# Normalising probabilities on VectorE and adding the rotated query's parts on GpSimd, with another order of the last attention

## The edit

The multiplication by the reciprocals moves from GpSimd (four `tensor_scalar`) to VectorE (one `tensor_tensor` with a broadcast operand), behind the reciprocal. The addition of the two rotated parts moves from VectorE to GpSimd. The transposes, heads and outputs come one pass (two half-passes) later in every list, and the transpose stands behind the next query instead of ahead of it. The transposes use bank 4 alone, the routing uses bank 5, and the queries' waits for the routing's readers of bank 0 are gone. The routing starts two half-passes later with its steps spaced anew; a group's scatters start at its step 13 instead of 11, and one step more of the third group's (`scatter_steps` 4 instead of 5) is left for `head`.

```diff
     m.next_norm = Norm(nc, m, sig, rows=m.row7[:, :, 0:D])
     r, w7 = m.router, m.weights = Router(nc, io, m, sig), Weights(nc, io, m, sig)
     done = m.xfinal
-    bank = B[0]
+    bank = B[5]
     m.cleared = sig("rows_cleared", 16 * 8)
     qp, qs, qf, qa = [sig(n, 32) for n in ("q_heads", "q_sin", "q_cos", "q_rope")]
     qlat, qlh = sig("qkv", 32), sig("qkv_hi", 32)
...
     pv, oh, y = [sig(n, 32) for n in ("heads", "heads_hi", "heads_out")]
     m.heads_read = oh.at(32)
     m.queries_done, m.y_done = qlat.at(32), y.at(32)
+    m.scatter_steps = 4
 
     def routing(k):
 
-        g = (k - 24) // 16
-        return g, k - 23 - 16 * g
+        g = (k - 26) // 16
+        return g, k - 25 - 16 * g
 
     def sync():
         S = nc.sync
...
             T.wait_ge(*m.qcl_done.at(g // 2 + 1))
         if k:
             T.wait_ge(*qf.at(k))
-        if k >= 13:
-            g, ago = routing(2 * k - 1)
-            if ago == 4:
-                T.wait_ge(*r.ht32.at(g + 1))
-            if ago == 6:
-                T.wait_ge(*r.lo.at(g + 1))
-            if ago == 8:
-                T.wait_ge(*r.sl.at(g + 1))
         c = slice(p * 128, p * 128 + 128)
         mm3(T, B[0][:, 0:256], m.QWh[:, 2 * p, :], m.QWl[:, 2 * p, :], m.qch[:, w], m.qcl[:, w], True, True)
         mm3(T, B[0][:, 256:512], m.QSh[:, c], m.QSl[:, c], m.qch[:, w], m.qcl[:, w], True, True).then_inc(qp.sem, 1)
...
 
     def tensor_turn(k):
         T.wait_ge(*pn.at(k + 1))
-        if k >= 2:
-            T.wait_ge(*pt.at(k - 1))
+        if k >= 1:
+            T.wait_ge(*pt.at(k))
         for i in range(4):
-            r = T.transpose(B[4 + k % 2][:, i * 128:i * 128 + 128], m.p6n[k % 5][:, i, :], m.ident[:])
+            r = T.transpose(B[4][:, i * 128:i * 128 + 128], m.p6n[k % 5][:, i, :], m.ident[:])
         r.then_inc(tr.sem, 1)
 
     def tensor_out(k):
...
         i.then_inc(y.sem, 1)
 
     def tensor():
-        for k in range(72):
-            if 6 <= k < 70 and k % 2 == 0:
-                tensor_turn(k // 2 - 3)
+        for k in range(74):
             if 0 < k < 64 and k % 2 == 0:
                 tensor_query(k // 2)
+            if 8 <= k < 72 and k % 2 == 0:
+                tensor_turn(k // 2 - 4)
             if 3 <= k < 67 and k % 2:
                 tensor_score((k - 3) // 2)
-            if 7 <= k < 71 and k % 2:
-                tensor_out((k - 7) // 2)
-            if k >= 9 and k % 2:
-                tensor_y((k - 9) // 2)
-            if k >= 24:
+            if 9 <= k < 73 and k % 2:
+                tensor_out((k - 9) // 2)
+            if k >= 11 and k % 2:
+                tensor_y((k - 11) // 2)
+            if k >= 26:
                 g, ago = routing(k)
-                if ago in (4, 6, 8):
-                    T.wait_ge(*qf.at(min(k // 2 + 1, 32)))
-                if ago == 4:
+                if g == 0 and ago == 5:
+                    T.wait_ge(*m.joined.at(4))
+                if ago == 5:
                     r.tensor_turn(g, bank)
-                if ago == 6:
+                if ago == 7:
                     r.tensor_logits(g, bank)
-                if ago == 8:
+                if ago == 9:
                     r.tensor_count(g, bank)
 
     def scalar_query(q):
...
         a.then_inc(ex.sem, 1)
 
     def scalar():
-        for k in range(72):
-            if 6 <= k < 70 and k % 2 == 0:
-                q = k // 2 - 3
-                A.wait_ge(*tr.at(q + 1))
-                A.copy(m.pt6n[q % 3][:].rearrange("p s n -> p (s n)"), B[4 + q % 2][:]).then_inc(pt.sem, 1)
+        for k in range(74):
             if 3 <= k < 67:
                 scalar_exp((k - 3) // 2, (k - 3) % 2)
             if 0 < k < 64 and k % 2 == 0:
                 scalar_query(k // 2)
-            if 7 <= k < 71 and k % 2:
-                q = (k - 7) // 2
+            if 8 <= k < 72 and k % 2 == 0:
+                q = k // 2 - 4
+                A.wait_ge(*tr.at(q + 1))
+                A.copy(m.pt6n[q % 3][:].rearrange("p s n -> p (s n)"), B[4][:]).then_inc(pt.sem, 1)
+            if 9 <= k < 73 and k % 2:
+                q = (k - 9) // 2
                 A.wait_ge(*pv.at(q + 1))
                 A.copy(m.op6[q % 2][:], B[6][:, 0:256]).then_inc(oh.sem, 1)
-            if k >= 24:
+            if k >= 26:
                 g, ago = routing(k)
-                if ago == 4:
+                if ago == 6:
                     r.scalar_turned(g, bank)
-                if ago == 8:
+                if ago == 9:
                     r.scalar_exps(g)
-                if ago == 10:
+                if ago == 11:
                     r.scalar_high(g)
             if k in (12, 16, 20, 24):
                 w7.scalar_high(k // 4 - 3)
...
         V.wait_ge(*qp.at(q + 1))
         V.tensor_tensor(m.qs6[j][:], B[0][:, 256:512], m.sint[:], ALU.mult).then_inc(qs.sem, 1)
         V.tensor_tensor(rope, B[0][:, 0:256], m.cosa[:], ALU.mult).then_inc(qf.sem, 1)
-        V.wait_ge(*qf.at(q + 1))
-        V.tensor_tensor(rope, rope, m.qs6[j][:], ALU.add).then_inc(qa.sem, 1)
+
+    def gpsimd_query(q):
+        rope = m.Q6[q % 2][:, 0, :]
+        G.wait_ge(*qf.at(q + 1))
+        G.tensor_tensor(rope, rope, m.qs6[q % 2][:], ALU.add).then_inc(qa.sem, 1)
+
+    def vector_normed(q):
+        V.wait_ge(*ex.at(2 * q + 2))
+        V.reciprocal(m.ri6n[q % 5][:], m.su6n[q % 5][:]).then_inc(ri.sem, 1)
+        V.wait_ge(*ri.at(q + 1))
+        V.tensor_tensor(m.p6n[q % 5][:], m.p6n[q % 5][:],
+                        m.ri6n[q % 5][:].unsqueeze(2).to_broadcast([P, 4, 128]), ALU.mult).then_inc(pn.sem, 1)
 
     m.first_query = {"tensor": lambda: tensor_query(0), "scalar": lambda: scalar_query(0),
-                     "vector": lambda: vector_query(0)}
+                     "vector": lambda: vector_query(0), "gpsimd": lambda: gpsimd_query(0)}
 
     def vector_masked(q):
         V.wait_ge(*sc.at(q + 1))
...
             v.then_inc(mn.sem, 1)
 
     def vector():
-        for k in range(72):
+        for k in range(74):
             if k == 3:
                 m.vector_window()
                 V.wait_ge(*m.window.at(1))
-            if k >= 24:
-                g, ago = routing(k)
-                if ago == 7:
-                    r.vector_mask(g, bank)
-                if ago == 9:
-                    r.vector_slots(g, bank)
             if 5 <= k < 69 and k % 2:
-                q = (k - 5) // 2
-                V.wait_ge(*ex.at(2 * q + 2))
-                V.reciprocal(m.ri6n[q % 5][:], m.su6n[q % 5][:]).then_inc(ri.sem, 1)
+                vector_normed((k - 5) // 2)
             if 0 < k < 64 and k % 2 == 0:
                 vector_query(k // 2)
             if 3 <= k < 67 and k % 2:
                 vector_masked((k - 3) // 2)
-            if k >= 24:
+            if k >= 26:
                 g, ago = routing(k)
                 if ago == 1:
                     r.vector_stats(g, done)
-                if ago == 2:
+                if ago == 3:
                     r.norm.vector_apply(g)
-                if ago in (9, 11):
-                    r.vector_own(2 * g + (ago - 9) // 2)
-                if ago in (10, 12):
-                    r.vector_row_weights(2 * g + (ago - 10) // 2)
-                if ago == 14:
+                if ago == 8:
+                    r.vector_mask(g, bank)
+                if ago == 10:
+                    r.vector_slots(g, bank)
+                if ago in (11, 13):
+                    r.vector_own(2 * g + (ago - 11) // 2)
+                if ago in (12, 14):
+                    r.vector_row_weights(2 * g + (ago - 12) // 2)
+                if ago == 15:
+                    r.vector_low(g)
+                if ago == 16:
                     r.vector_weights(g)
-                if ago == 13:
-                    r.vector_low(g)
-            if k >= 9 and k % 2 and (k - 9) // 2 % 8 == 7:
-                g = (k - 9) // 16
+            if k >= 11 and k % 2 and (k - 11) // 2 % 8 == 7:
+                g = (k - 11) // 16
                 V.wait_ge(*y.at(8 * g + 8))
                 for h in range(2):
                     t = 2 * g + h
...
 
     def gpsimd():
         r.gpsimd_small()
-        for k in range(72):
-            if 5 <= k < 69 and k % 2:
-                q = (k - 5) // 2
-                G.wait_ge(*ri.at(q + 1))
-                for i in range(4):
-                    p = m.p6n[q % 5][:, i, :]
-                    a = G.tensor_scalar(p, p, m.ri6n[q % 5][:, i:i + 1], 1.0, ALU.mult, ALU.mult)
-                a.then_inc(pn.sem, 1)
+        for k in range(74):
+            if 0 < k < 64 and k % 2 == 0:
+                gpsimd_query(k // 2)
             if k in (13, 17, 21, 25):
                 w7.gpsimd_low(k // 4 - 3)
-            if k == 22:
+            if k == 24:
                 r.gpsimd_places()
-            if k >= 24:
+            if k >= 26:
                 g, ago = routing(k)
-                if ago == 1:
+                if ago == 2:
                     r.norm.gpsimd_rstd(g)
```

(12 more changed lines are left out.)

## What the kernel has to compute

```python
# block 7: attention, b=2, lq=512, lk=128, H=16, HD=128, R=64
kv_c = kv @ W_kvc
q_c = q @ W_dq
q_nope = (q_c @ W_uq).reshape(b, lq, H, HD).transpose(0, 2, 1, 3)
q_rope = _rope((q_c @ W_qr).reshape(b, lq, H, R).transpose(0, 2, 1, 3), lq)
k_nope = (kv_c @ W_uk).reshape(b, lk, H, HD)
v = (kv_c @ W_uv).reshape(b, lk, H, HD)
k_rope = _rope(kv_c @ W_kr, lk)
scores = (einsum('bhqd,bkhd->bhqk', q_nope, k_nope) + einsum('bhqr,bkr->bhqk', q_rope, k_rope)) * scale
good = (k_ids <= qs) & (k_ids >= qs - LOOKBACK)
attn = softmax(where(good[:, None, :, :], scores, NEG), axis=-1)
out = einsum('bhqk,bkhd->bqhd', attn, v).reshape(b, lq, H * HD) @ W_o

# block 8: experts
routing_weights, selected = top_k(x @ gate_w, 8)
routing_weights = softmax(routing_weights, axis=-1)
# each row goes to its 8 experts (silu(gate) * up, then down); the results are weighted and added
```

## Where the time went without the edit

| | |
|---|---|
| time, median of 3 executions | 718.09 us (717.23 to 723.31) |
| the profiled execution | 714.05 us, span 712.2 us |
| first and last exponential of the last attention | 322.2 and 489.1 us |
| TensorE busy | 622.8 us, 87% of the span |
| VectorE busy | 516.7 us, 73% |
| ScalarE busy | 435.6 us, 61% |
| GpSimd busy | 385.3 us, 54% |

### One profiled run, no edit

The page is one execution under the profiler, slowest core; times in us unless marked ns, Lnnn a source line. Parts: engine busy times, 40 slices in busy tenths (PEclk is TensorE's granted clock), DMA queues, the critical chain, the costliest instruction groups (busy, mean ns, idle before and its releaser), DMA issues.

```text
span 712.2 us, 13926 instructions
## 1 busy us (share of the span) xinstructions
PE 622.8 (87%) x4832; PEld 508.4 (71%) x4836; DVE 516.7 (73%) x1517; ACT 435.6 (61%) x1162; POOL 385.3 (54%) x531
## 2 busy tenths in 40 slices
PE   4998979886889988898999879797898999999984
PEld 3897867663569964576777566574677999999852
DVE  6677368988975777865555747645787999999557
ACT  4553547974945448866765545544434899999710
POOL 3444693894630023732552664666771577767744
PEclk9999995988989999999999999989998999999998
DMA  8997001400020013009600110124355699999393
GB/s 319 335 307 264 1 1 55 168 12 1 1 48 0 2 63 159 2 1 322 230 1 1 51 60 34 51 74 154 138 171 179 227 310 318 328 313 310 117 364 150
DMA packets 47537, 100.48 MB, mean 141 GB/s; under 512 B 7365, under 2 KB 27926, under 8 KB 45956
## 3 DMA queue, kind: packets, MB, share of 16 engines
q1 hardware_dynamic: 40212, 82.33, 34.0%
q0 software_dynamic: 7248, 17.18, 6.6%
HBM read 60.04 MB, written 43.12 MB: 145 GB/s over the span
## 4 chain that ended last, share of the span: by engine, by line
PE 49%; DVE 23%; ACT 9%; POOL 9%; issue 7%; DMA 3%; SPq 0%; DVEq 0%; POOLq 0%; ACTq 0%
PE bank L332 9%; PE bank L334 9%; PE bank L333 9%; PE bank L2206 3%; POOL p6n L2368 3%; PE bank L2234 3%; PE bank L3207 3%; DVE X L3022 2%; PE bank L2214 2%; PE bank L2224 2%; ACT p L1000 2%; POOL slots_in L2885 1%; DVE st L358 1%; POOL hl L805 1%; DMA rw<-rows_out 1%
## 5 line engine op out<-in xcount | busy, mean ns | idle before, releaser
L3418 POOL DMA_INDIRECT rows_out<-ye,di x87 | 94.6, 1088 | 41.4 <-ACT ye L3295 20.7
L2368 POOL TENSOR_SCALAR p6n<-p6n,ri6n 128x128 f32<-128x128 f32 x128 | 46.0, 375 | 65.2 <-DVE ri6n L2333 64.8
L2268 ACT ACTIVATE p6n<-sc6n,mn6n 128x128 f32<-128x128 f32 x128 | 50.3, 395 | 46.0 <-DVE mn6n L2313 46.0
L2885 POOL DMA_INDIRECT slots_in<-row,si x64 | 66.1, 1032 | 20.6 <-issue 16.2
L332 PE MATMUL bank<-x7h,w7h 128*96 128x192 f32 x232 | 63.5, 274 | 0.0
L333 PE MATMUL bank<-x7l,w7h 128*96 128x192 f32 x232 | 59.1, 255 | 0.0
L334 PE MATMUL bank<-x7h,w7l 128*96 128x192 f32 x232 | 58.9, 254 | 0.0
L372 POOL TENSOR_TENSOR rs<-ve,neghalf 128x2 f32<-128x2 f32 x32 | 23.2, 726 | 65.2 <-DVE ve L366 65.0
L332 PE MATMUL bank<-w7h,h7h 96*128 96x256 f32 x164 | 48.7, 297 | 6.6 <-DVE h7l L2998 5.9
L2708 DVE TENSOR_TENSOR w7l<-w7f,w7h 128x640 fp32r<-128x640 f32 x60 | 49.0, 817 | 2.3 <-ACT w7h L2703 1.5
L2301 DVE TENSOR_TENSOR qs<-bank,sint 128x256 f32<-128x256 f32 x32 | 13.5, 423 | 48.1 <-PE bank L334 48.1
(11 more groups left out here) (421 smaller groups left out, 2295.8 us busy)
## 6 DMA issues: line engine op xcount, KB each, us to landing
w7f<-in_w SPq DMA_DIRECT2D x64, 320.0 KB, 4.6
xe<-slots_in SPq DMA_DIRECT2D x29, 432.0 KB, 5.4
slots_in<-zt SPq DMA_DIRECT2D x7, 1728.0 KB, 17.8
rows_out<-zt SPq DMA_DIRECT2D x8, 1024.0 KB, 10.5
rw<-rows_out SPq DMA_DIRECT2D x4, 2048.0 KB, 8.9
w0raw<-in_w SPq DMA_DIRECT2D x3, 768.0 KB, 10.9
wo<-in_w_o SPq DMA_DIRECT2D x1, 2048.0 KB, 11.7
raw<-in_w SPq DMA_DIRECT2D x2, 704.0 KB, 3.8
```

The source lines that it names most:

```text
L2268: a = A.activation(m.p6n[q % 5][:, i, :], m.sc6n[q % 3][:, i, :], ACT.Exp, bias=m.mn6n[q % 5][:, i:i + 1], scale=-1.0, accum_out=m.su6n[q ...
L2368: a = G.tensor_scalar(p, p, m.ri6n[q % 5][:, i:i + 1], 1.0, ALU.mult, ALU.mult)
L2885: G.indirect_dma_start(out=m.buf_in, out_offset=bass.IndirectOffsetOnAxis(ap=m.si7[:, t, j:j + 1], axis=0), in_=m.row7[:, t, :], in_offset ...
L3418: G.indirect_dma_start(out=m.buf_out, out_offset=bass.IndirectOffsetOnAxis(ap=m.di7[:, q:q + 1], axis=0), in_=m.ye7[q % NY][:], in_offset= ...
```

## A guess before measuring

The prediction took TensorE to bound the last attention: 19 us of waits removed plus about 2 us from a higher clock, less 5 us for VectorE's bursts, is 16 us, so 718 becomes 702 us, range 693 to 712.

## Measured

New time over old: 0.964, so faster.

The kernel takes 691.93 us (median of 10 executions, 689.89 to 697.07) against 717.66 us before in the same comparison: 0.964 of the time, with a 95% interval of 0.9604 to 0.9677. That is 25.7 us less.

A forecast was written before the change was run, and what follows sets the result against it.

The forecast's parts named there:

- TensorE paces the attention and waits 19 us for probabilities: Last attention: TensorE bounds it; 13 transposes waited 19.1 us in all for GpSimd's normalised probabilities, and these waits go.
- GpSimd's relief: Last attention: the change takes 1.5 us of multiplying per query off GpSimd, leaving one add estimated at 0.62 us.
- the slack: Last attention: the transposes move one query back, so normalising the probabilities has a pass of slack.
- The clock's share: Last attention: about 2 us come back as TensorE's clock stays higher.
- The 5 us taken off for VectorE's bursts: Last attention: 5 us subtracted from the gain because VectorE's bursts now hold the probabilities too.
- VectorE's work: Last attention: about 0.27 us more per query, roughly 3.2 us of a 4.28 us pass, with room without routing.
- The sum: Last attention: 19 us of waits and about 2 us of clock, less 5 us for bursts, give 16 us.
- The way to slower, the add standing behind scatters: GpSimd's queue in the attention: 22 later scores wait 1.2 us each, losing 26 us, giving 725 us; held unlikely.

## Looking back

### Why the forecast had the sign and the mechanism, but too small a size

The main cause: TensorE took each query's probabilities so soon after GpSimd was due to deliver them that scatters and waits in GpSimd's queue became waits on TensorE, 19.1 us in 13 passes. Moving the transposes, heads and outputs (and with them the routing) one pass later, and nothing else, took the kernel from 716.20 to 690.92 us, as far as the whole change (717.66 to 691.93 us).

- **That TensorE paces the attention and waits 19 us for probabilities** was right. In the trace from 370 to 500 us before, the transposes of 13 passes waited 19.1 us for GpSimd's products; after the change none does.
- **The credit for it** was given first to GpSimd's relief, with the slack as an addition. Either does most of it alone: exchanging the two operations in the old order gave 695.26 us (20.1 us less), the new order with GpSimd still multiplying gave 691.59 us. In the latter, from 410 to 450 us, GpSimd was busy 33.0 of 40 us while TensorE was busy 39.5. Once the order is there, the exchange is worth nothing measurable.
- **The clock's share, put at about 2 us,** is the step that failed: the term was too small. From the attention's first exponential to the experts' first product TensorE was busy 151.5 us before and 139.3 us after, 12.2 us less with the same number of matmuls (1204 and 1208), and the mean clock rose from 0.94 to 1.00. A mean of 0.94 over 175.4 us is some 21 us at half clock, so the clock explains at most half of these 21 us, an estimate of 10 us. In an experiment, giving TensorE transposes inside the waits whose results nobody uses kept the clock full in the passes and saved 6.5 us, although the wait for GpSimd stayed. The forecast saw mean clocks of 0.91 to 0.96, and did not work out what the stretches at half clock behind them cost. Before, the clock was at half in or just behind four waits of 1.8 to 3.1 us. The Trainium skill (TensorE: Matmul & The Clock Gate, HAM oscillation — how this bites in real kernels) tells of waits, there for DMA, that make the clock fall, so that the next matmuls start slowly; this trace agrees, with those four.
- **The 5 us taken off for VectorE's bursts** came about as forecast, and what repays them was not foreseen. TensorE's waits other than for probabilities grew from 3.0 to 8.6 us, 7.0 us of them for ScalarE's copies. With the products on GpSimd in the same new order those are 2.3 us, and from the first to the last exponential it takes 133.0 us instead of 138.8. But there the drain, from the last exponential to the experts, takes 14.7 us instead of 9.1, with products behind scatters. So the two kernels are equal (691.59 and 691.93 us): the bursts cost as much as the relief at the end brings, in one trace of each.
- **VectorE's work** was not sized well. It was put at 3.2 us of a pass of 4.28 us; by its busy share before (22.9 of 40 us from 330 to 370 us) it had 2.4 us, so 2.7 us with the 0.27 us more. The product took 978 ns in the mean instead of 692, so with an add of 425 ns gone it is 0.55 us more per query, and VectorE came to 3.0 us (28.5 of 40 us).
- **The sum** of the forecast was 19 for the waits and 2 for the clock less 5 for the bursts, 16 us. In the two traces, from the first exponential on, 20.9 us of waits for probabilities go, 5.6 us of other waits come, and TensorE is busy 12.2 us less: 27.5 us, where the attention is 27.4 us shorter. So most of the gap between the forecast and the result is the busy time, and most of that fits the clock. Of the 27.4 us, 1.7 us are lost ahead of the attention and 3.2 us behind it, for reasons not shown; the medians differ by 25.7 us.
- **The way to slower, the add standing behind scatters,** did not come about. After the change TensorE never shows a wait for GpSimd's add between 330 and 500 us, though the add took 851 ns in the mean where 620 were estimated.
- **A part that the forecast did not see:** at the start of each group's routing GpSimd stood for VectorE's variance, up to 4.05 us, with a query's probabilities behind it. GpSimd needed it for a power, the next norm's inverse root. Taking this power half a pass later, alone in the old order, gave 706.52 us (8.8 us less), 3.6 us of it by shorter waits; the clock stayed full in those passes, but was at half for 10.0 us in the drain, so this run does not show what the rest is.

### What to carry to other kernels

When an engine waits for a product of a queue that works in order and also carries uneven work (scatters, waits for another engine), first take the consumer one pass later if the buffers allow it; here that alone did as much as moving the work. Compare with the load before moving it: an engine that was busy 33 of 40 us was no limit once its delays were buffered, and cost time at the end alone, where the pipeline drains and no slack is left. Count short waits on TensorE together with the clock that falls behind them, and read the fall from stretches, not from a mean.

### What the runs showed of the hardware

VectorE's product of 128x512 took 691 to 1252 ns after the change. GpSimd's add of 128x256, released by the same query, ran beside 19 of the 32 products, which took 946 to 1252 ns (at 343.40 us 1.23 us, with the add from 343.37 to 344.10 us). The 13 others took 691 to 739 ns, those beside a scatter among them. The routing's product of the same width took 691 to 693 ns in all 8 executions before, and 691 to 1106 ns after. The Trainium skill (SBUF — State Buffer, Who interferes with whom) says that a VectorE instruction with two inputs in SBUF contends with a GpSimd instruction that reads SBUF; the trace agrees, with up to 0.56 us for one product. It also calls the ports that they share an exclusive lock: by the trace's spans, of which GpSimd's are rough, 0.69 us behind an add that ended 0.70 us after the product's start would be an estimate of 1.39 us, and 1.23 us were measured.
